# Cross-attention and mixture-of-experts attention on one core: four drafts, U's rows ahead of the weights, projections loaded by expert pairs

### What is the reference?

```python
# block 1: cross attention, 8 heads of 64
n = layernorm(x)
q, k, v = n @ Wq, ctx @ Wk, ctx @ Wv
x = x + softmax(q @ k.T * 64**-0.5) @ v @ Wo + bo
# block 2: causal attention, one head of 64, mixed over 16 experts by routing weights rw
n = layernorm(x)
logits = normalize(n) @ normalize(sim_matrix) - sigmoid(gates)
rw = softmax over the experts with logits > 0 (the best 2 where there is none)
q, k, v = [sum_e rw[..., e] * (n @ W[e]) for W in (q_proj, k_proj, v_proj)]
a = softmax(causal(q @ k.T / 8)) @ v
x = x + sum_e (rw[..., e] * a) @ o_proj[e]
```

### What does the change do?

Later groups use four drafts, chosen by slot, in place of two chosen by the job's parity; drafts 2 and 3 lie in the low halves of the mix (mixs_lo), so ScalarE and GpSimd wait for their stores before they write there. In the opening, all rows of U are stored before the loads of the first expert projections, the load of G for batch 1 is issued ahead of them, the layer norm, transposes and scores of batch 1 are added, and the output product of batch 0 moves into step -1. Expert projections are loaded by expert pairs, two adjacent rows of 64 floats at a time (512 B), so that chunk cc holds every second column of x; x2n is transposed with a stride of two and sim_matrix is laid out alike. Wq is loaded once and doubled by GpSimd.

```diff
+    DRAFT = {"E1": 0, "E2": 2, "E3": 3, "M1": 1, "L1": 0, "L2": 1}
+    FIRST_USE = (0, 1, 4, 5)
...
+        drafts = [first_drafts[k] for k in FIRST_USE]
...
-        def proj_piece(cc, quarter):
...
+        def proj_piece(ep):
+
+            cols = slice(E + 2 * ep * QKV, E + 2 * (ep + 1) * QKV)
+            loads = [(lambda s, k=k: s[:, 0:2 * QKV * CC].rearrange("p (k e x) -> p k e x", k=3, e=2)[:, k, :, :],
+                      w_[2 * ep:2 * ep + 2, :, :].rearrange("e (p a) d -> p e (a d)", a=CC))
                      for k, w_ in enumerate((q_proj, k_proj, v_proj))]
...
             load_x(0)
-            load_weights(range(1, 4))
+            sp.dma_start(wq_rows[:, :, :], Wq.rearrange("(a p) i -> p a i", p=P)).then_inc(wq_in, 16)
+            load_weights(range(3, 4))
...
             for f in range(H):
                 store_g(0, f)
             load_x(1)
+            load_g(1)
             for f in range(H):
                 store_u(0, f)
-                if f == 3:
-                    load_weights(range(6, 9))
+            load_weights(range(6, 9))
...
-                        for k in range(FIRST_DRAFTS):
-                            pe.wait_ge(first_out[k], first_stored(2 * H)[k])
+                        for s in range(H, 2 * H, 2):
+                            pe.wait_ge(first_out[s % FIRST_DRAFTS], first_stored(s + 1)[s % FIRST_DRAFTS])
...
-                                               x2n[:, t, cc * P:(cc + 1) * P], ident[:, :])
+                                               x2n[:, t, :].rearrange("p (q a) -> p a q", a=CC)[:, cc, :], ident[:, :])
...
-                weights(n, W_QKV[ep * 2 // E4])
+                weights(n, W_QKV + ep)
...
+            def draft_free(gm, kind, f):
+
+                i, slot = step_of(gm, kind, f), SLOT[kind, f]
+                at_k = DRAFT[slot]
+                if stored(at_k, i, slot, False):
+                    act.wait_ge(draft_out[at_k], stored(at_k, i, slot, False))
+                else:
+                    act.wait_ge(first_out[FIRST_USE[at_k]], first_stored(2 * H)[FIRST_USE[at_k]])
+                if at_k >= 2 and on(i - 2):
+                    act.wait_ge(y2_fill, at(1, i - 2, 0))
+                return drafts[at_k]
...
-                if gm > 1 or f >= 2:
-                    act.wait_ge(draft_out[slot], stored(gm) + 16 * (f // 2))
+                to = draft_free(gm, "g", f)
...
+                act.wait_ge(draft_out[2], stored(2, n + 1, "E2", True))
                 c_part(n, C_PT, p2T[0][:, :, :].rearrange("p a b -> p (a b)"), bank_c(C_PT)[:, 0:3 * P])
...
+            pool.wait_ge(wq_in, 16)
+            for cc in range(CC):
+                for r in range(2):
+                    G.tensor_copy(stage[1 + cc][:, 0:SP_COLS].rearrange("p (h k d) -> p h k d", h=H, k=2)[:, :, r, :],
+                                  wq_rows[:, cc, :].rearrange("p (h d) -> p h d", h=H)).then_inc(wq_twice, 1)
...
             def c_mix(n, j):
+                if j == 2:
+                    pool.wait_ge(draft_out[3], stored(3, n + 1, "E3", True))
                 pool.wait_ge(mix_hi, at(4, n, j))
...
-                nxt, ahead, now, before, earlier = i + 2, i + 1 or -1, i, i - 1, i - 2
+                nxt, ahead, now, before, earlier = i + 2, i + 1, i, i - 1, i - 2
+                normed, rows, probs_of = [n if n >= start else -1 for n, start in ((nxt, 2), (ahead, 2), (ahead, 1))]
```

More of the change, by code:

```diff
@@ L88, in job, with step_of, stored @@
         return (gm, kind, f) if 1 <= gm < GROUPS else None
-    def stored(gm):
-        return 16 * (H // 2 + H) * (gm - 1)
+    DRAFT = {"E1": 0, "E2": 2, "E3": 3, "M1": 1, "L1": 0, "L2": 1}
+    FIRST_USE = (0, 1, 4, 5)
+    def step_of(gm, kind, f):
+        r = [SLOT[kind, f] in jobs and jobs[SLOT[kind, f]] == (kind, f) for jobs in JOBS].index(True)
+        return 3 * (gm - 1) + r if r < 2 else 3 * (gm - 2) + 2
+    def stored(draft_k, i, slot, itself):
+        count = 0
+        for at_step in range(-1, i + 1):
+            for s in A_ORDER:
+                if at_step == i and s == slot and not itself:
+                    return count
+                if DRAFT.get(s) == draft_k and job(at_step, s):
+                    gm, kind, f = job(at_step, s)
+                    count += {"g": 16, "u": 16 * len(u_rows(f))}.get(kind, 0)
+                if at_step == i and s == slot:
+                    return count
+        return count
     def u_rows(f):
@@ L262, in xattn_moe_kernel @@
         g_in, u_in = sem("g_in"), sem("u_in")
-        draft_out = [sem(f"draft_out{k}") for k in range(2)]
+        draft_out = [sem(f"draft_out{k}") for k in range(4)]
         first_out = [sem(f"first_out{k}") for k in range(FIRST_DRAFTS)]
@@ L328, in output_piece @@
             return ([(lambda s, r=r: s[r * D:(r + 1) * D, 0:HB * C].rearrange("p (h c) -> p h c", h=HB),
-                      Wo.rearrange("(h d) c -> d h c", h=H)[:, heads, :]) for r in range(2)], hi,
-                    [(hi[rows, e * C:(e + 1) * C], hi[rows, e * C:(e + 1) * C], rows, slice(e * C, (e + 1) * C))
+                      Wo.rearrange("(h d) c -> d h c", h=H)[:, heads, :]) for r in range(2)],
+                    [(hi, lambda s: s[:, 0:HB * C])],
+                    [(hi[rows, e * C:(e + 1) * C], hi[rows, e * C:(e + 1) * C], lambda s, rows=rows, e=e: s[rows, e * C:(e + 1) * C])
                      for e in range(HB) for rows in [slice(D, P) if e % 2 == 0 else slice(0, D)]])
@@ L349, in xattn_moe_kernel @@
             context_piece(wk, Wk),
-            *[query_piece(cc) for cc in range(CC)],
+            *[([], [], []) for cc in range(CC)],
             context_piece(wv, Wv),
             *[output_piece(k) for k in range(2)],
-            *[proj_piece(cc, quarter) for quarter in range(4) for cc in range(CC)],
+            *[proj_piece(ep) for ep in range(EP)],
             *[chunked_piece([t[:, k * EP // 2:(k + 1) * EP // 2, :] for t in wo2],
@@ L356, in xattn_moe_kernel @@
         ]
-        W_K, W_Q, W_V, W_O, W_QKV, W_O2 = 0, 2, 3, 5, (7, 9, 11, 13), 15
-        assert len(PIECES) == W_O2 + 1 and all(piece[1] is None or piece[1].shape[1] <= SP_COLS for piece in PIECES)
-        STAGE = (0, 1, 2, 0, 1, 2, 0, 1, 2, 0, 1, 2, 1, 2, 1, 1)
+        W_K, W_Q, W_V, W_O, W_QKV, W_O2 = 0, 2, 3, 5, 6, 15
+        assert len(PIECES) == W_O2 + 1 and 2 * QKV * CC <= SP_COLS
+        STAGE = (0, 1, 2, 0, 1, 2, 0, 1, 2, 0, 1, 2, 1, 1, 1, 1)
         def loads_before(piece):
@@ L391, in store_g @@
                 sp.wait_ge(g_evac, at(H, gm, f))
-                b0, src, out_sem = (0, draft[:, f % 2, :], draft_out[f % 2]) if gm else (1, first_drafts[f % FIRST_DRAFTS], first_out[f % FIRST_DRAFTS])
+                at_k = DRAFT[SLOT["g", f]]
+                b0, src, out_sem = (0, drafts[at_k], draft_out[at_k]) if gm else (1, first_drafts[f % FIRST_DRAFTS], first_out[f % FIRST_DRAFTS])
                 sp.dma_start(g_dram[gm, b0:GB, :, f * 4 * NC:(f + 1) * 4 * NC].rearrange("b p x -> p b x"),
@@ L397, in store_u @@
             def store_u(gm, f):
-                hc, slot = f // 2, (H + f) % FIRST_DRAFTS
-                src, out_sem = (draft[:, f % 2, :], draft_out[f % 2]) if gm else (first_drafts[slot], first_out[slot])
+                hc, slot, at_k = f // 2, (H + f) % FIRST_DRAFTS, DRAFT[SLOT["u", f]]
+                src, out_sem = (drafts[at_k], draft_out[at_k]) if gm else (first_drafts[slot], first_out[slot])
                 sp.wait_ge(u_evac, at(H, gm, f))
@@ L413, in load_g @@
                 if gm:
-                    for k in range(2):
-                        sp.wait_ge(draft_out[k], stored(gm) + 16 * (H // 2))
+                    for k in range(4):
+                        if stored(k, step_of(gm, "g", H - 1), SLOT["g", H - 1], True):
+                            sp.wait_ge(draft_out[k], stored(k, step_of(gm, "g", H - 1), SLOT["g", H - 1], True))
                 else:
@@ L424, in load_u @@
                 if gm:
-                    for k in range(2):
-                        sp.wait_ge(draft_out[k], stored(gm + 1))
+                    for k in range(4):
+                        sp.wait_ge(draft_out[k], stored(k, step_of(gm, "u", H - 1), SLOT["u", H - 1], True))
                 else:
@@ L475, in step @@
                     load_u(i + 1)
-                turn("E0")
-                weights(1, 15)
-                if on(i + 2) and i + 2 > 0:
+                if on(i + 2) and i + 2 > 1:
                     load_g(i + 2)
-                weights(-1, 9)
-                weights(0, 12)
+                weights(0, 11)
                 turn("E1")
-                weights(0, 13)
+                weights(1, 14)
                 if on(i - 2):
@@ L486, in step @@
                 turn("E2")
+                weights(0, 12)
                 turn("E3")
-                weights(-1, 10)
+                weights(1, 15)
                 turn("M1")
-                weights(-1, 11)
-                weights(0, 14)
-                turn("M2")
+                weights(-1, 9)
```

(119 more changed lines are left out.)

118 lines of the change are left out of this document (57 added, 61 removed), and 2 rows, old and new, of the table OPENING.

### Where does the old version spend its time?

How to read it: one execution, slowest core, us unless ns; L and a number is a source line. 1 busy time by engine, 2 the same in 40 slices (tenths; PEclk the granted TensorE clock), 3 DMA queues, 4 the chain that set the end, 5 groups by cost and what they waited for, 6 DMA issues and landing times.

```text
span 2786.3 us, 54203 instructions
## 1 busy us (share of the span) xinstructions
PE 2546.6 (91%) x17308; PEld 2474.8 (89%) x17308; DVE 2124.1 (76%) x6115; ACT 1582.2 (57%) x5118; POOL 1102.5 (40%) x1739
## 2 busy tenths in 40 slices
PE   5499999999999999999999999999989999999997
PEld 4489898899989999899989889999989899999986
DVE  5477787787778778777878778777778778787874
ACT  5455555565555555565556555565555556565642
POOL 1134344344434434434434434444434434443442
PEclk7699999999999999999999999999999999999998
DMA  4655554464655554554555555465555455465431
GB/s 130 192 169 162 162 179 149 159 188 130 194 169 157 163 164 158 146 180 140 184 165 168 160 159 163 144 184 158 161 162 179 149 158 181 129 196 160 153 100 42
DMA packets 298213, 441.99 MB, mean 159 GB/s; under 512 B 36900, under 2 KB 209892, under 8 KB 289867
## 3 DMA queue, kind: packets, MB, share of 16 engines
q1 hardware_dynamic: 228299, 370.37, 41.5%
q10 hardware_dynamic: 69632, 68.17, 9.9%
HBM read 255.39 MB, written 181.83 MB: 157 GB/s over the span
## 4 chain that ended last, share of the span: by engine, by line
PE 65%; DMA 14%; DVE 9%; ACT 6%; issue 4%; SPq 1%; POOL 1%; ACTq 0%; DVEq 0%; POOLq 0%
PE bank_b L516 10%; PE bank_b L517 10%; PE bank_b L518 9%; DMA u_dram<-draft 7%; DMA g_dram<-draft 6%; PE bank_c L516 5%; PE bank_c L517 5%; PE bank_c L518 4%; PE bank_a L516 4%; PE bank_a L517 4%; PE bank_a L518 4%; DVE acc L1391 2%; DVE both L1285 1%; ACT mix L1060 1%; PE bank_c L735 1%
## 5 line engine op out<-in xcount | busy, mean ns | idle before, releaser
L516 PE MATMUL bank_b<-wqkv_hi,x2T_lo 128*128 128x384 f32 (+1 forms) x2048 | 729.7, 356 | 12.0 <-ACT acc L1021 11.8
L1391 DVE SCALAR_TENSOR_TENSOR acc<-bank_b,rw,acc 128x192 f32<-128x192 f32 x1792 | 654.9, 410 | 111.5 <-PE bank_b L518 108.4
L517 PE MATMUL bank_b<-wqkv_lo,x2T_hi 128*128 128x384 f32 (+1 forms) x2048 | 698.9, 341 | 0.0
L518 PE MATMUL bank_b<-wqkv_hi,x2T_hi 128*128 128x384 f32 (+1 forms) x2048 | 695.6, 340 | 0.0
L1708 POOL TENSOR_TENSOR mixs_lo<-mix,mixs_hi 128x512 fp32r<-128x512 f32 x256 | 380.6, 1518 | 185.4 <-ACT mixs_hi L1090 185.4
L991 ACT ACTIVATE probs<-bank_a,s_max 128x77 f32<-128x77 f32 x1024 | 318.8, 329 | 204.4 <-DVE s_max L1324 204.3
L516 PEld LDWEIGHTS bank_b<-wqkv_hi,x2T_lo 128*128 128x128 f32 x2048 | 390.0, 190 | 21.9 <-ACT acc L1021 19.8
L517 PEld LDWEIGHTS bank_b<-wqkv_lo,x2T_hi 128*128 128x128 f32 x2048 | 390.7, 191 | 0.0
L518 PEld LDWEIGHTS bank_b<-wqkv_hi,x2T_hi 128*128 128x128 f32 x2048 | 389.0, 190 | 0.0
L516 PE MATMUL bank_c<-wo_hi,mixs_lo 128*128 128x256 f32 x1024 | 287.9, 281 | 3.7 <-POOL mixs_lo L1708 3.7
L517 PE MATMUL bank_c<-wo_lo,mixs_hi 128*128 128x256 f32 x1024 | 286.9, 280 | 0.0
(11 more groups left out here) (216 smaller groups left out, 6532.5 us busy)
## 6 DMA issues: line engine op xcount, KB each, us to landing
gq<-g_dram SPq DMA_DIRECT2D x63, 1232.0 KB, 5.7
g_dram<-draft SPq DMA_DIRECT2D x168, 462.0 KB
rw_all<-rw_dram ACTq DMA_DIRECT2D x128, 512.0 KB, 6.8
uo<-u_dram SPq DMA_DIRECT2D x63, 1024.0 KB
u_dram<-draft SPq DMA_DIRECT2D x169, 308.0 KB
xt<-in_x_dram SPq DMA_DIRECT2D x64, 256.0 KB, 5.1
out_dram<-mix SPq DMA_DIRECT2D x64, 256.0 KB, 3.9
u_dram<-draft SPq DMA_DIRECT2D x85, 156.0 KB
```

The lines of the kernel that those rows point to most:

```text
L516: nc.tensor.matmul(dst, lhs[1], rhs[0], start=start, stop=False)
L517: nc.tensor.matmul(dst, lhs[0], rhs[1], start=False, stop=False)
L518: return nc.tensor.matmul(dst, lhs[0], rhs[0], start=False, stop=stop)
L1391: V.scalar_tensor_tensor(acc[:, t, k, :], src, rw[:, t, e:e + 1], acc[:, t, k, :], ALU.mult, ALU.add).then_inc(b_evac, 1)
```

### How fast was the old version?

| | before |
|---|---|
| median of 3 runs | 2785.38 us |
| the profiled execution, its own time | 2788.08 us |
| its span in the profile | 2786.3 us |
| mean granted TensorE clock | 0.957 |
| TensorE (PE) busy | 2546.6 us, 91% |
| TensorE weight loads (PEld) busy | 2474.8 us, 89% |
| VectorE (DVE) busy | 2124.1 us, 76% |
| ScalarE (ACT) busy | 1582.2 us, 57% |
| GpSimd (POOL) busy | 1102.5 us, 40% |
| DMA packets, of these under 512 B | 298213, 36900 |
| moved by DMA | 441.99 MB |
| chain that ended last | PE 65%, DMA 14%, DVE 9%, ACT 6%, issue 4% |

### What happened to the run time?

Faster: a run takes 5.4% less time than it did.

The kernel after the change takes 2635.11 us (median of 4 runs, 2633.95 to 2636.09) against 2784.93 us before (4 runs). The ratio is 0.9463, with a 95% interval of 0.9446 to 0.9479: 5.4% faster, about 150 us.

A forecast was written before the change was run, and what follows sets the result against it. The prediction took TensorE to bound the steady part, idle mostly in two waits behind ScalarE's draft stores. Its sum was 2785 - 58 - 36 - 30 - 16 = 2645, plus perhaps 10 for new waits: 2655 us, range 2605 to 2710.

The forecast's parts named there:

- The two terms for waits in the steady part: TensorE's waits before the context transpose (-58 us) and before the second attention's scores (-36 us), shortened by four drafts.
- the gain in the opening: U's stores ahead of the weights, first U product behind other jobs, half as many short rows per weight load: -30 us.
- The term for the clock: TensorE's granted clock: 36 stalls fewer, each sparing about half a microsecond of the lower level, -16 us.
- The wait before the context transpose: TensorE at L596, waiting for a U draft's eviction: 62.2 us in 18 waits go nearly whole, -58 us.
- The wait before the scores: TensorE at L735, second attention, waiting for q and k: of 57.4 us about 18 long waits of 2 us go, -36.
- New waits: Drafts in mixs_lo must be out before p2T and low halves are written, weights cut by expert pairs: perhaps 10 us back.
- The rival: x2n transposes (L701) twice as long, +38 us; draft waits on ScalarE and GpSimd, +126; ends at 2809 us; slower: chance 0.03.

### Why was the prediction right?

The prediction was 2655 us, in a range of 2605 to 2710; measured were 2635.11 us. The two terms for waits in the steady part were right in cause and close in size. One step, the gain in the opening, failed outright. The term for the clock was put at a third of its size. That these two misses nearly cancelled is luck: with the opening alone put at what it gave, 1 us, the same sum would have come to 2684 us, 49 us too much.

**The main cause: two drafts stall ScalarE, and through it TensorE.** A draft is the buffer from which the result of a job of G or U is stored to DRAM. It could be filled again only when its store had left; ScalarE waited for that (109.5 us for U and 64.6 us for G between 400 and 2680 us), the evictions behind it in ScalarE's program came late, and TensorE waited for them. With the number of drafts put back to two and all else of the change kept, the kernel took 2789.1 us, a ratio of 1.0007 (0.9995 to 1.0019) to the kernel before. So none of the 150 us comes without the four drafts, and the rest of the change gives nothing by itself. Four drafts without the rest were not run.

**The wait before the context transpose, foretold as 58 us.** Right: TensorE's wait for the eviction of a U draft, 62.2 us in the steady stretch and 68.5 us in the whole span, went to nothing. With U's jobs alone on two drafts it returned (61.6 us in 400 to 2500 us), and the kernel took 2741.6 us.

**The wait before the scores, foretold as 36 us.** Right, and slightly small: TensorE's wait for the eviction of q and k, 67.3 us in the whole span, fell to 22.1, so 45 us (57.4 to 16.7 us in the steady stretch). It hung on G's drafts as foretold: with G's jobs alone on two drafts, it returned (51.3 us in 400 to 2500 us), the other did not, and the kernel took 2699.4 us. What stays is short, at most 0.5 us at a time in the steady part.

**The clock, foretold as 16 us.** The mechanism was right, the size a third of it. The prediction took about half a microsecond for each of 36 stalls (its 16 us are 0.44 us each). The trace shows about 4 us at the 1.2 GHz level after a stall of 4.38 us, in which matmuls start every 0.32 us and not every 0.18 us: 2 us lost. Over the span, 152 us of gain less 103 us of waits leaves 49 us. That these are the clock and not lateness of the other engines shows in TensorE's busy time, which holds no waits: 2546.6 us before and 2498.7 us after for the same 17308 matmuls, 47.9 us. It was also tested for U's stalls, where the same reckoning leaves 38.9 us. With 24 idle matmuls put in each of those stalls, the granted clock between 400 and 2500 us rose from 0.98 to 1.00, the stall and the idle matmuls in it together took about as long as the stall had (69.3 and 65.4 us), the kernel became 16 to 22 us faster, and 2.4 us were left. For G's stalls (23.9 us left with G's jobs alone on two drafts) no such matmuls were tried; there TensorE's busy time is 22.5 us longer than after the change. The Trainium skill, "TensorE: Matmul & The Clock Gate", section "HAM oscillation", describes waits on DMA that let the clock fall again and again, and counts a throttled stretch at half its length as lost. The trace agrees (about 4 us at the lower level, 2 us lost), with the difference that TensorE here waits for an eviction and only through it for a store.

**The opening, foretold as 30 us.** This step failed. The prediction took the end of TensorE's 25.6 us wait for the rows of U, and a busier TensorE from 60 to 100 us, as time saved. The first half came true: the 25.6 us wait for U's rows vanished, TensorE was busy 24.3 and not 12.3 us between 60 and 100 us, and batch 0's first projection after its routing was 18 us earlier (123.4 and 141.1 us). But the first output is issued at 203.8 us, where it was 204.7, so 0.9 us of the 30 arrived. What failed is to have counted a wait that ends in the opening as gain, without following it to the first output. The late weights share one stage (a tile in which a weight lies until it is split into its high and low halves), each load waits for the split of the one before it, and after the change ScalarE stood 15.4 us in its queue for o_proj and 6.6 us for a projection, with its other work behind. When the last expert pair and half of o_proj got stages of their own, the first output came 16.2 us earlier and the kernel took 2618.1 us, 17 us less than after the change. The wait for the projection stayed there, so it is the two waits for o_proj that the run points to, by their size; it moved all these loads at once. The order of U's rows and the weights was not tried by itself.

**New waits, foretold as 10 us.** Right in size only, by luck: TensorE's wait for ScalarE to open acc, the sum over the experts, grew from 11.8 to 22.7 us. It is not where the prediction looked for it. The two drafts that lie in the low halves of the mix were to make ScalarE and GpSimd wait before they write there, and no such wait shows in the trace. That TensorE runs closer behind ScalarE once the large stalls are gone would account for the growth; it was not tested.

**The rival: transposes of x2n, now with a stride of two, twice as long (+38 us), and waits for the two new drafts (+126 us).** Neither came true. The waits do not show, as said. In 400 to 2520 us, 220 of the transposes are busy 34.6 us with a mean of 279 ns, against 32.9 us and 272 ns in the steady part before:

```profile
L716 PE MATMUL bank_b<-ident,mix 128*128 128x128 f32 x220 | 34.6, 279 | 0.0
```

The stride does show in the loads of these transposes, where x2n is read as the weights. One load took 140 ns before and 202 ns after the change, but loads overlap other matmuls, and all 220 are busy only 6.3 us longer. Before and after:

```profile
L701 PEld LDWEIGHTS bank_b<-ident,mix 128*128 128x128 f32 x220 | 27.3, 140 | 2.0
L716 PEld LDWEIGHTS bank_b<-ident,mix 128*128 128x128 f32 x220 | 33.6, 202 | 0.0
```

The sum of what was measured, -68.5 - 45.2 + 10.9 - 49.2 = -152.0 us, is that of the spans by its making, since the 49.2 are what is left. Against the prediction (-58 - 36 - 30 - 16 + 10), the clock's 33 us more made up for the opening's 29 us less; the two waits of the steady part gave 20 us more than foretold.

The Trainium skill, "Perfetto Trace Analysis", section "Optimization Strategy", says that a gap that repeats on the engine that should be saturated can mean that there is no room for the next tile, and names the number of buffers. Here the gap stood once in each group of three steps, 18 times in 2280 us, and it went when two drafts became four, so the trace agrees.

### What carries over to other kernels?

Follow a repeating stall of the bounding engine back through the engine that evicts to the buffer it waits for, and count jobs between two uses of that buffer against the time that its store takes; count also the slower clock behind each stall, which here cost about half as much as the waits themselves (49 and 103 us). A gain in an opening is one only if the first output moves: look at what the next stages wait for, here weights that shared one stage. A wait that ends earlier is no gain when the same engine then stands in its queue for something else.

### What did the runs show of the hardware?

In the kernel before, a stall of 2.89 us before the scores was followed by 1 us at full spacing (0.12 us from one 128x256 matmul to the next) and then by about 3.4 us at 0.21 us, so here the clock fell when the engine was already busy again:

```profile
1085.32 0.30 PE L735 MATMUL bank_c<-mixs_hi 128*128 128x128 f32 x1 [2.89 <-DVE mixs_hi L1402]
...
1086.09 0.28 PE L518 MATMUL bank_a<-uo,pT_hi 128*128 128x256 f32 x1
1086.21 0.29 PE L516 MATMUL bank_a<-uo,pT_lo 128*128 128x256 f32 x1
...
1089.50 0.40 PE L517 MATMUL bank_a<-uo,pT_hi 128*128 128x256 f32 x1
1089.71 0.31 PE L518 MATMUL bank_a<-uo,pT_hi 128*128 128x256 f32 x1
```

Another stall, of 2.72 us, in the kernel with U on two drafts, was followed by no slow stretch at all. The stall, and the window behind it, with a granted clock of 1.00:

```profile
1027.21 0.62 PE L617 MATMUL bank_a<-ident,ct 116*128 116x116 f32 x4 [2.72 <-DVE draft L1350]
```

```profile
1027.00:1032.00 5.00, 4.28 (x32) 3.99 (x33) 3.78 (x19) 4.11 (x14) 2.66 (x11) 1.00 0.30 86
```

The cost of a stall is an average over such cases. With 480 idle matmuls more, 60.7 us of work, a kernel became 16 to 22 us faster.

DMA packets under 512 B fell from 36900 to 20340 with the change, nearly all of it in the first 200 us (from 19295 to 2783). With two drafts, this and all else of the change together moved the time by nothing that could be measured (a ratio of 1.0007, 0.9995 to 1.0019).
